# A decoder block on one core: state steps, final addition and gate products of a pass moved between engines and slots

### Which function is being tuned?

```python
x = x + _L0_attn_ref(_layernorm(x), conv_w, conv_b, x_proj_w, dt_proj_w, dt_proj_b, A_log, D_param)
x = x + _L0_xattn_ref(_layernorm(x), ctx_512, Wq, w_kc_q, w_kc_kv, W_qr, W_kr, Wo)
x = x + _L0_ffn_ref(_layernorm(x), gate_w, w1, w2, w3, sw1, sw2, sw3)

# state-space layer: 16 states per channel; h is a running sum over time, y sums over the states
dt = softplus(dt_raw @ dt_proj_w.T + dt_proj_b)
h[t] = exp(max(dt * A, LOG_EPS)) * h[t - 1] + max(dt * B * xc, 1e-38)
y = einsum('bts,btds->btd', C_ssm, h) + D_param * xc

# feed-forward layer: all experts are computed; combine holds the two best per token
h = jnp.einsum('td,edh->eth', xt, w1)
u = jnp.einsum('td,edh->eth', xt, w3)
y = jnp.einsum('eth,ehd->etd', jax.nn.silu(h) * u, w2)
routed = jnp.einsum('etd,te->td', y, combine)
shared = jax.nn.silu(xt @ sw1) * (xt @ sw3) @ sw2
```

### What was edited?

1. `UNITS`: the state step between attention and the feed-forward tiles goes to a new slot behind the first pair's rotation products (`PRE_TOO`); the eight steps in the tiles start at tile 0 instead of tile 1; the steps in the pairs are shifted.
2. The final addition of a pass (`final_add`) runs behind the first state step of the next pass, not ahead of it.
3. The last two additions into `y` of passes 1 to 3 go from VectorE to GpSimd, and the last product with C goes to tile 8.
4. `log1p` goes from pair 6 to pair 5, `series` from pair 6 to pair 7, `dt` from pair 7 to tile 8.
5. `DOWN_LAG` goes from 7 to 4; the transposes of the tail (`tail_yt`, `tail_x2t`) go to other tiles.
6. In a feed-forward tile ScalarE copies the second matrix product `u` into `act_h`, GpSimd multiplies it by the gate and then by VectorE's result; VectorE keeps one operation.

```diff
-UNITS = [1, 1, 0, 1, 1, 1, 1, 1, 0, 1, 0, 1, 1, 1, 1, 1, 1, 1, 1, 0, 0, 0, 0]
-PRE, LN_SLOT, TILE0 = 0, HP + 1, HP + 2
-TAIL_Y, TAIL_LN = 9, 10
-FRONT = [["ln"], ["conv"], ["silu"], ["split"], ["abs"], [], ["log1p", "series"], ["dt"]]
+UNITS = [1, 1, 1, 0, 1, 1, 1, 0, 1, 1, 0, 1, 1, 1, 1, 1, 1, 1, 1, 0, 0, 0, 0, 0]
+PRE, PRE_TOO, PAIR0, LN_SLOT, TILE0 = 0, 1, 2, HP + 2, HP + 3
+TAIL_C, TAIL_Y, TAIL_LN = 8, 9, 10
+FRONT = [["ln"], ["conv"], ["silu"], ["split"], ["abs"], ["log1p"], [], ["series"]]
+DT_AT = 8
...
-DOWN_LAG = 7
-QUERY_AT = (8, 10, 12)
+DOWN_LAG = 4
+QUERY_AT = (9, 11, 12)
...
 # gpsimd
             def ffn_tile(g, m):
                 n = g * MT + m
-                pool.wait_ge(*s.at("ffn", (n + 1) * FFN_N))
+                pool.wait_ge(*s.at("act_u", n + 1))
                 pool.wait_ge(*s.at("act_g", n + 1))
-                nc.gpsimd.tensor_tensor(act_h[:, m, :], th_f[:, m % 2, :], gw[:, m % 2, :],
+                nc.gpsimd.tensor_tensor(act_h[:, m, :], act_h[:, m, :], gw[:, m % 2, :],
+                                        ALU.mult).then_inc(s["pool_gu"], 1)
+                pool.wait_ge(*s.at("pool_gu", n + 1))
+                pool.wait_ge(*s.at("ffn", n + 1))
+                nc.gpsimd.tensor_tensor(act_h[:, m, :], act_h[:, m, :], th_f[:, m % 2, :],
                                         ALU.mult).then_inc(s["pool_act"], 1)
...
                 for m in range(MT):
+                    if ahead and m == TAIL_LN:
+                        rstd(1, g + 1)
                     ffn_tile(g, m)
                     for n in states(TILE0 + m, ahead):
                         unit(g + 1, n)
-                    if ahead and m == TAIL_LN:
-                        rstd(1, g + 1)
+                    if ahead and m == TAIL_C:
+                        pool.wait_ge(*s.at("unit", (g + 2) * NS * UNIT_N))
+                        add_y(g + 1, NS - 2)
+                        add_y(g + 1, NS - 1)
...
 # scalar
                 nc.scalar.activation(th_f[:, m % 2, :], hu_ps(2 * m)[:, :], ACT.Tanh,
                                      scale=0.5).then_inc(s["act_tf"], 1)
+                evict(act_h[:, m, :], hu_ps(2 * m + 1)[:, :], "act_u")
...
+                if ahead:
+                    tail_hq(g + 1)
                 ffn_gate(g, MT - 1)
                 if ahead:
-                    tail_hq(g + 1)
                     keys(g + 1)
...
 # vector
-                f.link(V.scalar_tensor_tensor(out=th, in0=th, scalar=1.0, in1=hb[:, :], op0=ALU.add, op1=ALU.mult))
-                f.mark(V.tensor_tensor(th, th, ub[:, :], ALU.mult))
+                V.scalar_tensor_tensor(out=th, in0=th, scalar=1.0, in1=hu_ps(2 * m)[:, :], op0=ALU.add,
+                                       op1=ALU.mult).then_inc(s["ffn"], 1)
...
             def body(g, ahead, further):
                 for n in states(PRE, ahead):
                     unit(g + 1, n)
+                if g:
+                    final_add(g - 1)
                 products(g, 0)
+                for n in states(PRE_TOO, ahead):
+                    unit(g + 1, n)
...
                     for n in states(TILE0 + m, ahead):
                         unit(g + 1, n)
+                    if further and m == DT_AT:
+                        front["dt"](g + 2)
+                    if ahead and m == TAIL_C:
+                        times_c(g + 1, NS - 1)
                     if ahead and m == TAIL_Y:
                         tail_y(g + 1)
                     if ahead and m == TAIL_LN:
                         tail_ln(g + 1)
                 if ahead:
                     hq_lo(g + 1)
-                dve.wait_ge(*s.at("pe_w2", (g + 1) * MT))
-                for j, b in enumerate(w2_ps):
-                    V.tensor_tensor(x2[:, 2 * j:2 * j + 2, :], x2[:, 2 * j:2 * j + 2, :],
-                                    b[:, :].rearrange("p (t d) -> p t d", t=2), ALU.add).then_inc(s["x2_ready"], 1)
...
 # tensor
                     for n in now:
                         send(g + 1, n)
-                    if ahead and m == TAIL_Y:
+                    if ahead and m == TAIL_C:
                         send_c(g + 1, NS - 1)
+                    if ahead and m == TAIL_LN:
+                        tail_yt(g + 1)
+                    if ahead and m == MT - 1:
+                        tail_x2t(g + 1)
                     if m >= 2:
                         ffn_gate(g, m - 1)
-                    if ahead and m == TAIL_LN + 1:
-                        tail_yt(g + 1)
                     if m >= DOWN_LAG:
                         ffn_down(g, m - DOWN_LAG, ahead)
                 ffn_gate(g, MT - 1)
                 for m in range(MT - DOWN_LAG, MT):
-                    if ahead and m == MT - DOWN_LAG + 1:
-                        tail_x2t(g + 1)
                     ffn_down(g, m, ahead)
```

More of the change, by code:

```diff
@@ L97, with y_n, y_base @@
 SLOTS = 3
-Y_N = NS - 3
-DOWN_LAG = 7
-QUERY_AT = (8, 10, 12)
+def y_n(g):
+    return NS - 1 if g else NS - 3
+def y_base(g):
+    return sum(y_n(i) for i in range(g))
+DOWN_LAG = 4
+QUERY_AT = (9, 11, 12)
 GATE_N = 29
-FFN_N = 2
 def before(g, per, s, depth):
@@ L114 @@
                                    "pe_qb"], 1),
-          "scalar": dict.fromkeys(["act_g", "act_hq"], 1),
+          "scalar": dict.fromkeys(["act_g", "act_hq", "act_u"], 1),
           "gpsimd": dict.fromkeys(["pool_at", "pool_act", "kv", "y_add"], 1),
@@ L295, in build @@
             kv pe_kv act_kb pe_qb prod_done pe_qp act_qp pe_sc softmax act_ex pool_at pe_at act_at pe_ctx
-            act_ctx pe_wo x2_ready pe_x3t act_x3t pe_logit act_ge gate pe_comb act_comb pe_hu pe_g act_tf
+            act_ctx pe_wo x2_ready pe_x3t act_x3t pe_logit act_ge gate pe_comb act_comb pe_hu pe_g act_tf act_u pool_gu
             ffn act_g pool_act pe_w2 pe_prep1 pe_prep2 pe_prep3 prep2_out prep3_out""".split()
@@ L495, in unit, with add_y @@
                 last = n - 2
-                if 1 <= last <= Y_N:
+                if 1 <= last <= NS - 3:
                     pool.wait_ge(*s.at("unit", (g * NS + n - 1) * UNIT_N + 4))
[L498 to L501, removed]
+                    add_y(g, last)
+            def add_y(g, n):
+                pool.wait_ge(*s.at("hc", g * NS + n + 1))
+                pool.wait_ge(*s.at("y_add", y_base(g) + n - 1))
+                nc.gpsimd.tensor_tensor(y[:, :, :], y[:, :, :], h[:, n % SLOTS], ALU.add).then_inc(s["y_add"], 1)
             def norm(g, p):
@@ L532, in body @@
                         rstd(0, g + 2)
-                    for n in states(1 + p, ahead):
+                    for n in states(PAIR0 + p, ahead):
                         unit(g + 1, n)
@@ L743, in body @@
                     decay(g + 1, n)
+                for n in states(PRE_TOO, ahead):
+                    decay(g + 1, n)
                 for p in range(HP):
@@ L940, in unit @@
                 if n > SLOTS:
-                    dve.wait_ge(*s.at("y_add", g * Y_N + n - SLOTS))
+                    dve.wait_ge(*s.at("y_add", y_base(g) + n - SLOTS))
                 elif n == SLOTS:
@@ L949, in _, with tail_rest @@
             tail_s = Steps(dve, s, "tail", TAIL_N)
+            def tail_rest(g):
+                rest, last = h[:, (NS - 2) % SLOTS], h[:, (NS - 1) % SLOTS]
+                dve.wait_ge(*s.at("hc", (g + 1) * NS))
+                V.tensor_tensor(last, last, rest, ALU.add).then_inc(s["y_tail"], 1)
+                dve.wait_ge(*s.at("y_tail", 1))
+                dve.wait_ge(*s.at("y_add", y_base(g + 1)))
+                V.tensor_tensor(y[:, :, :], y[:, :, :], last, ALU.add).then_inc(s["y_tail"], 1)
+                dve.wait_ge(*s.at("y_tail", 2))
             def tail_y(g):
                 tail_s.start(g)
[L953 to L960, removed]
+                dve.wait_ge(*s.at("y_add", y_base(g + 1)))
                 for k in range(KD):
@@ L1023, in softmax_inv @@
                 sm.mark(V.reciprocal(sm_s[:, 2, :], sm_s[:, 1, :]))
-            f = Steps(dve, s, "ffn", FFN_N)
             def ffn_tile(g, m):
-                f.start(g * MT + m)
                 dve.wait_ge(*s.at("act_tf", g * MT + m + 1))
-                hb, ub = hu_ps(2 * m), hu_ps(2 * m + 1)
                 th = th_f[:, m % 2, :]
-                f.link(V.scalar_tensor_tensor(out=th, in0=th, scalar=1.0, in1=hb[:, :], op0=ALU.add, op1=ALU.mult))
-                f.mark(V.tensor_tensor(th, th, ub[:, :], ALU.mult))
+                V.scalar_tensor_tensor(out=th, in0=th, scalar=1.0, in1=hu_ps(2 * m)[:, :], op0=ALU.add,
+                                       op1=ALU.mult).then_inc(s["ffn"], 1)
             gate = Steps(dve, s, "gate", GATE_N)
@@ L1102, in _ @@
                             ALU.subtract).then_inc(s["gate_split"], 1)
+            times_c(0, NS - 1)
+            tail_rest(0)
             tail_y(0)
@@ L1105, in _, with final_add @@
             hq_lo(0)
+            def final_add(g):
+                dve.wait_ge(*s.at("pe_w2", (g + 1) * MT))
+                for j, b in enumerate(w2_ps):
```

(23 more changed lines are left out.)

### Where does the old version spend its time?

How to read it: one execution, slowest core, us unless ns; L and a number is a source line. 1 busy time by engine, 2 the same in 40 slices (tenths; PEclk the granted TensorE clock), 3 DMA queues, 4 the chain that set the end, 5 groups by cost and what they waited for, 6 DMA issues and landing times.

```text
span 1167.9 us, 11872 instructions
## 1 busy us (share of the span) xinstructions
PE 879.9 (75%) x4144; PEld 603.2 (52%) x4144; DVE 836.1 (72%) x1103; ACT 368.4 (32%) x1039; POOL 314.1 (27%) x184
## 2 busy tenths in 40 slices
PE   2277446789856688789956687799966679899798
PEld 1144135455555356445645355455763457466676
DVE  4898997698968993598967994479679963342531
ACT  1465522244522321234521331235403311243121
POOL 4013321012222671012213772012235730101031
PEclk9699555899977788899977898899978989999899
DMA  8057701111101223311101222221002304211151
GB/s 269 27 216 270 260 1 28 55 54 46 36 1 54 86 72 103 105 55 45 37 1 37 80 90 77 92 80 50 33 16 81 91 30 149 81 46 37 36 168 53
DMA packets 43994, 91.98 MB, mean 79 GB/s; under 512 B 8032, under 2 KB 19552, under 8 KB 43328
## 3 DMA queue, kind: packets, MB, share of 16 engines
q1 hardware_dynamic: 43936, 91.23, 23.8%
HBM read 76.02 MB, written 15.20 MB: 78 GB/s over the span
## 4 chain that ended last, share of the span: by engine, by line
DVE 44%; PE 36%; issue 8%; ACT 4%; POOL 2%; DMA 0%; SPq 0%; DVEq 0%; ACTq 0%; POOLq 0%
PE bank L1162 13%; DVE h L944 10%; PE bank L1283 7%; PE bank L1408 6%; DVE v L929 5%; DVE region L1005 3%; DVE da L936 3%; DVE v L938 3%; DVE h L921 2%; PE bank L1296 2%; DVE region L1032 2%; PE bank L1332 2%; PE bank L1321 2%; DVE region L1033 2%; PE bank L1387 1%
## 5 line engine op out<-in xcount | busy, mean ns | idle before, releaser
L1162 PE MATMUL bank<-x_hi,w_hl 128*128 128x512 f32 x752 | 279.4, 431 | 42.4 <-DVE region L1032 42.4
L1162 PEld LDWEIGHTS bank<-x_hi,w_hl 128*128 128x128 f32 x752 | 150.0, 200 | 90.8 <-issue 59.2
L514 POOL TENSOR_TENSOR region<-region 128x512 f32<-128x512 f32 x52 | 105.4, 2026 | 201.8 <-ACT region L555 201.8
L1283 PE MATMUL bank<-region,n_mat 128*64 128x512 f32 x512 | 125.9, 637 | 38.0 <-DVE region L1005 37.9
L1162 PE MATMUL bank<-x_lo,w_hl 128*128 128x512 f32 x376 | 154.1, 410 | 0.0
L500 POOL TENSOR_TENSOR y<-y,h 128x1024 f32<-128x1024 f32 x52 | 129.9, 2499 | 82.4 <-DVE h L944 82.4
L508 POOL TENSOR_TENSOR region<-region,sm_s 128x512 f32<-128x512 f32 x32 | 39.2, 1226 | 417.8 <-DVE sm_s L1023 417.8
L944 DVE TENSOR_TENSOR_SCAN h<-da,v 128x1024 f32<-128x1024 f32 x64 | 146.7, 2292 | 2.2
L555 ACT ACTIVATE region<-bank 128x512 f32<-128x512 f32 x116 | 69.3, 597 | 224.7 <-PE bank L1283 141.2
L1005 DVE TENSOR_TENSOR region<-bank,rope_q 128x1024 f32<-128x1024 f32 x96 | 115.2, 1221 | 23.9 <-PE bank L1162 19.5
L631 ACT ACTIVATE region<-bank,sm_s 128x64 f32<-128x64 f32 x256 | 76.2, 323 | 90.7 <-DVE sm_s L1017 90.7
(11 more groups left out here) (170 smaller groups left out, 1300.6 us busy)
## 6 DMA issues: line engine op xcount, KB each, us to landing
w_hl<-w_split SPq DMA_DIRECT2D x52, 512.0 KB, 4.0
w_hl<-w_split SPq DMA_DIRECT2D x32, 768.0 KB, 4.3
w<-in_w SPq DMA_DIRECT2D x52, 128.0 KB, 2.1
w_split<-w_hl SPq DMA_DIRECT2D x8, 768.0 KB, 3.7
x<-in_w SPq DMA_DIRECT2D x13, 256.0 KB, 5.5
x_raw<-in_x SPq DMA_DIRECT2D x4, 512.0 KB, 4.8
region<-in_wq SPq DMA_DIRECT2D x1, 2048.0 KB, 11.1
w_split<-x_hi SPq DMA_DIRECT2D x4, 512.0 KB, 4.8
```

Source lines behind the costliest of these rows:

```text
L514: nc.gpsimd.tensor_tensor(act_h[:, m, :], th_f[:, m % 2, :], gw[:, m % 2, :], ALU.mult).then_inc(s["pool_act"], 1)
L1162: last = mm(b, l, r, start=i_ == 0, stop=i_ == len(pairs) - 1)
L1283: last = mm(r2[hd * DC:(hd + 1) * DC, :], n_mat[:, p, c, blk, :], prod[:, tile, c, :], start=i_ == 0, stop=i_ == len(todo) - 1)
```

### How long did it take before?

| what | value |
|---|---|
| median of 3 runs | 1170.85 us (1169.83 to 1172.92) |
| profiled execution: its time, its span | 1169.78 us, 1167.9 us |
| busy: TensorE, VectorE, ScalarE, GpSimd | 879.9, 836.1, 368.4, 314.1 us |
| chain that ended last: VectorE, TensorE, issue | 44%, 36%, 8% |
| pass 0, tiles with state steps, 377 to 433 us: TensorE, VectorE, GpSimd busy | 42.34, 55.14, 39.77 us of 56 |
| pass 0, end of the tiles and start of pass 1, 433 to 473 us: the same | 33.16, 18.94, 7.41 us of 40 |
| pass 0, from the last projection (338.4 us) to the second half of the logits (360.35 us) | 21.9 us |
| pass 3, the same stretch (1080.2 to 1097.6 us) | 17.4 us |

### What happened to the run time?

Run time went down by 1.2%.

The changed kernel takes 1157.28 us (median of 4 runs, 1156.90 to 1159.21) against 1171.88 us (1169.83 to 1173.87): a ratio of 0.9879, 95% interval 0.9857 to 0.9901, or 14.6 us less. The profiled execution took 1159.21 us, its span 1157.3 us. Busy time of VectorE went from 836.1 to 841.1 us although it lost 52 operations of 0.69 us and the six additions into `y`, and that of GpSimd from 314.1 to 396.5 us.

What follows compares the result with a forecast made beforehand. VectorE was taken to bound the feed-forward tiles that carry a state step. The terms, 3 x (4 + 3 + 2.5) + 2 x 4 = 36.5 us, were cut to 32 us for unseen stalls: 1139 us, range 1118 to 1162.

Steps and rivals of the forecast that it cites:

- the tile period: Feed-forward tiles with a state step: about 6.7 us each after 7.23, 4 us saved per pass over eight tiles.
- The rival named in the prediction: Tiles with two GpSimd products at 2.71 us: 7.8 us on GpSimd, tiles 0.6 us longer, about 1176 us; slower 0.09.
- The front steps: Attention in the first two passes: moving `dt` out gives 4 us in each.
- the tail: End of a pass: lag 4 moves three down products (5.2 us) forward, final addition gives back 1.3; 3 us net per pass.
- the state step that leaves the normalisation joint: Joint of 21.9 us: saves 4.5 us, costs perhaps 2 in the first pair; 2.5 us in each of three passes.
- The reserve: Whole kernel: of the 36.5 us summed only 32 are kept, for stalls that can't be seen.

### Why the prediction had the direction and not the size

**The outcome.** The change is two changes of opposite sign. The moves between slots (state steps, front steps, final addition, tail) save 40.7 us: the kernel with them and the old gate products took 1131.46 us where the kernel before took 1172.19. The new gate products cost 25.8 us of that: the whole change took 1157.28 us. The second product on GpSimd is what costs: without it the changed kernel took 1123.26 us, 34.0 us less, and the operation taken off VectorE gives only 8.2 us back (1131.46 - 1123.26). Put alone into the kernel before, the new gate products cost 25.7 us (1197.93). What is left of the two is the 14.6 us measured. The forecast was 32 us less, 1139 us, with a range of 1118 to 1162. That the time still lies in the range is luck: 12 us were to be saved in the tiles and 25.8 were lost, and against these 37.8 us the moves gave some 16 us more than their terms, and 4.5 us had been kept in reserve.

**The step that failed: the tile period.** The prediction took the second operation (0.69 us) off VectorE, which bounds the tiles with a state step, and expected 6.7 us a tile after 7.23, 4 us saved in each of three passes. It had read that a GpSimd product takes 2.71 us beside a state step and 1.29 us without, and had put down the difference as a delay of about 1.4 us per tile that falls on GpSimd alone. The delay goes both ways. VectorE's maxima on `da` and `v` and its scan, whose operands all lie in SBUF, and GpSimd's operations ran one after the other in the trace: the maximum on `da` grew from 0.68 to as much as 2.44 us, the scan from 2.29 to 3.23 or more, with no semaphore in between. The tiles took 8.3 us on average, not 6.7: the eight scans of pass 0 start within 58.3 us (seven intervals), where they took 50.6 us in the kernel before. Of the 25.8 us some 2.6 lie elsewhere, in the last pass, beside which no scan runs (63.2 us from routing to final addition with one product, 65.8 with two).

**Why the kernel before did not show it.** There, GpSimd's product ran right behind the scan and its `y` addition while VectorE worked on operands from a PSUM bank: two feed-forward operations of 0.69 us and two products of 1.2 us, 3.8 us in all. The timelines of the kernel before show it, VectorE's first:

```profile
413.50 2.29 DVE L944 TENSOR_TENSOR_SCAN h<-da,v 128x1024 f32<-128x1024 f32 x1
415.83 0.69 DVE L1032 SCALAR_TENSOR_TENSOR region<-region,bank 128x512 f32<-128x512 f32 x1
416.55 0.69 DVE L1033 TENSOR_TENSOR region<-region,bank 128x512 f32<-128x512 f32 x1
417.16 1.21 DVE L929 TENSOR_TENSOR v<-u,bank 128x1024 f32<-128x1024 f32 x1
418.29 1.21 DVE L921 TENSOR_TENSOR h<-h,bank 128x1024 f32<-128x1024 f32 x1
419.42 0.68 DVE L936 TENSOR_SCALAR da<-da 128x1008 f32<-128x1008 f32 x1
```

```profile
414.57 2.29 POOL L514 TENSOR_TENSOR region<-region 128x512 f32<-128x512 f32 x1 [2.60 <-ACT region L555]
416.82 2.41 POOL L500 TENSOR_TENSOR y<-y,h 128x1024 f32<-128x1024 f32 x1
```

The product ends 1.07 us after the scan (416.86 against 415.79), and the `y` addition ends at 419.23, 0.19 us before VectorE issues the next maximum on `da`. The waiting was all on GpSimd's side, where it cost nothing, and 0.19 us were left. The three SBUF operations (0.68 + 0.61 + 2.30 = 3.6 us) plus the addition (2.38) and one product (1.29) make 7.3 us by whole rows, about the period of 7.23 that VectorE's own list gave. A second product no longer fitted: by the same sum 8.6 us, somewhat more than the 8.3 measured, since an operation that has been held up ends sooner after the other than its row alone is long (1.07 us against 1.29 for the product). Also the operation that was taken off VectorE read a PSUM bank; it was part of the time in which GpSimd could run freely.

The Trainium skill says this of the two engines in "SBUF — State Buffer", section "SBUF: two separate sides": VectorE and GpSimd share a pair of SBUF ports, held exclusively for a whole instruction by whichever starts first, and this touches VectorE's operations in a two-port mode or with two SBUF inputs. The trace agrees: the maximum on `da` took 2.44 us where a `y` addition held it up, and VectorE's operations with one PSUM operand kept their 0.69 and 1.21 us. What a GpSimd product added behind a scan, 1.07 us, was a little less than its row of 1.29 us.

**The rival named in the prediction.** It let the tiles grow by 0.6 us because GpSimd would need 7.8 us a tile and become the full queue, and came to about 1176 us. The tiles did grow, by 1.1 us, and `y` did come late at the tail, but GpSimd's three operations in such a tile added up to 6.6 us and it still had idle time (14.1 us between 362 and 421 us); the growth lies in VectorE's own rows. So its sign for the tiles was right and its mechanism was not, and the moves saved more than it set against the growth.

**The front steps: mis-sized, 20.0 us and not 8.** The prediction counted only `dt` leaving attention, 4 us in each of the first two passes. With `log1p`, `series` and `dt` put back to their old pairs the changed kernel took 1177.26 us, 20.0 us more. The prediction put the move of `log1p` at nothing. Together with `series` and a state step it made pair 6 take 21.8 us in the kernel before, and 23.1 us with the three steps put back. The change also takes the state step out of pair 5, so that with the three steps put back this pair held no side work: it took 9.6 us and ended in 5.44 us in which VectorE waited for the scores. With `log1p` in it the pair takes 10.4 us, 0.8 more for 5.6 us of VectorE's rows, and pair 6 takes 11.8. What the prediction lacked is that a pair has a length that TensorE and the chain of waits set, below which VectorE's work is nearly free. Whether the front steps' moves are worth as much with the state step left in pair 5 was not tried.

**The other moves: somewhat under.** The forecast had 3 us for the tail and a net 2.5 us for the state step that leaves the normalisation joint, 16.5 us in three passes. Measured, the 40.7 us of all moves less the 20.0 of the front steps leaves 20.7 us, if the front steps are worth as much without the new gate products, which was not tried. In pass 2, which has no front steps, the stretch from the last pair to the routing went from 35.8 to 31.0 us, and with the old gate products that from the routing to the next pass from 118.3 to 112.9: 4.8 us and 5.4 us. The extra state step behind the first pair's products lies between the final addition and the first pair's row maxima. With the old gate products that stretch took 12.6 and 13.0 us ahead of passes 1 and 2, and 11.8 us ahead of pass 3, which has no such step: an estimate of about 1 us, where 2 us were allowed for. Which part of the tail the 5.4 us come from (the shorter lag, the later final addition, the start one tile earlier) was not taken apart.

**The reserve.** 4.5 us were kept back for stalls out of sight. Such a stall was there, at the tail: in the changed kernel VectorE waited 4.12 us for GpSimd's last `y` addition ahead of the tail of pass 0, and with the old gate products 1.16 us. The 3 us between the two belong to the cost of the new gate products.

### What carries over to other kernels?

When rows of the same operation differ in length (GpSimd's product took 2.71 us beside a state step and 1.29 us without), find out which operation of the other engine lies in the gap before adding anything to either: add the SBUF-only operations of VectorE and all operations of GpSimd as if they were one queue, and leave out VectorE's operations that read PSUM. By whole rows that sum was somewhat too large here (8.6 us for a period of 8.3, 7.3 for 6.9 with one product). If it exceeds the period, moving work from VectorE to GpSimd can make VectorE slower, as here, and an operation that read PSUM takes nothing out of the sum when it goes; what moving an operation with all its operands in SBUF would give was not tried. And judge side work by the slot that it lands in: here a pair of heads that already waited took 5.6 us of work for 0.8 us, while two pieces in one slot made it 11.3 us longer (23.1 against 11.8).

### What did the runs show of the hardware that had not been expected?

The holding up is symmetric and leaves no trace as a wait: VectorE's busy time in the tiles rose (maximum on `da` from 0.68 to 1.48 us on average, scan from 2.29 to 2.91) while the view shows next to no idle time ahead of these rows. Front steps with SBUF operands are hit in the same way: with the old gate products, `dt`'s first operation took 3.13 us in tile 8, beside a `y` addition, and 1.17 us in pair 7 of the kernel with the front steps put back. A busy VectorE is therefore not a working VectorE.
